# Wide input rows, a residual summed on TensorE, and a reordered start

**Profiler page.** How to read it: one execution, slowest core, us unless ns; L and a number is a source line. 1 busy time by engine, 2 the same in 40 slices (tenths; PEclk the granted TensorE clock), 3 DMA queues, 4 the chain that set the end, 5 groups by cost and what they waited for, 6 DMA issues and landing times.

```text
span 94.0 us, 1396 instructions; the slowest of 8 cores (92.9 to 94.0 us)
## 1 busy us (share of the span) xinstructions
PE 85.6 (91%) x447; PEld 67.3 (72%) x447; DVE 70.7 (75%) x172; ACT 57.3 (61%) x119; POOL 13.1 (14%) x32
## 2 busy tenths in 40 slices
PE   5969994969999799999999999999996999999960
PEld 5968993949996346499964566998453579987830
DVE  5457998977989998797999769689856964646230
ACT  5137995999698994544789586368983322252000
POOL 4020044652030005202200020020002000200000
PEclk9999999999999999999999999999999999999999
DMA  0949999999900790000020000002000002000003
GB/s 2 257 109 334 276 324 284 326 373 299 186 18 3 204 334 20 0 7 0 31 80 0 0 0 0 0 0 112 7 0 0 3 0 112 0 0 0 0 0 112
DMA packets 3192, 8.96 MB, mean 95 GB/s; under 512 B 407, under 2 KB 818, under 8 KB 3186
## 3 DMA queue, kind: packets, MB, share of 16 engines
q1 hardware_dynamic: 2978, 8.09, 26.9%
q0 software_dynamic: 208, 0.80, 4.2%
HBM read 7.04 MB, written 1.05 MB: 86 GB/s over the span
## 4 chain that ended last, share of the span: by engine, by line
PE 61%; DMA 12%; DVE 10%; ACT 8%; SPq 3%; issue 1%; DVEq 0%; ACTq 0%
PE up_ps L362 22%; DMA wd_raw<-w_down 12%; PE down_ps L301 7%; PE down_ps L318 7%; PE down_ps L308 7%; PE hT_ps L335 4%; ACT wd_hi L523 3%; DVE wd_lo L783 3%; DVE nd L701 3%; PE up_ps L384 2%; PE up_ps L378 2%; PE up_ps L375 2%; PE front_ps L246 2%; PE down_ps L283 2%; PE down_ps L271 2%; ACT wd_lo L527 2%
## 5 line engine op out<-in xcount | busy, mean ns | idle before, releaser
L362 PE MATMUL up_ps<-wu_raw,h_all 128*128 128x512 f32 x54 | 25.5, 596 | 0.7 <-ACT h_all L509 0.7
L362 PEld LDWEIGHTS up_ps<-wu_raw,h_all 128*128 128x128 f32 x54 | 9.5, 190 | 7.9 <-issue 6.7
L496 ACT ACTIVATE act_h<-down_ps 128x384 f32<-128x384 f32 x12 | 5.9, 492 | 10.8 <-DVE lg L760 7.6
L318 PE MATMUL down_ps<-wd_lo,n_hi 128*128 128x384 f32 (+1 forms) x48 | 11.4, 345 | 0.0
L301 PE MATMUL down_ps<-wd_hi,n_hi 128*128 128x384 f32 (+1 forms) x48 | 10.8, 349 | 0.0
L308 PE MATMUL down_ps<-wd_hi,n_lo 128*128 128x384 f32 (+1 forms) x48 | 10.4, 338 | 0.0
L701 DVE TENSOR_TENSOR_SCAN nd<-decay_row,nd 128x516 f32<-128x516 f32 x8 | 9.8, 1225 | 0.6 <-ACT nd L466 0.4
L301 PEld LDWEIGHTS down_ps<-wd_hi,n_hi 128*128 128x128 f32 x48 | 8.6, 188 | 1.6 <-issue 1.5
L241 PE MATMUL up_ps<-sm 128*128 128x128 f32 x78 | 9.0, 275 | 0.0
L241 PEld LDWEIGHTS up_ps<-sm 128*128 128x128 f32 x78 | 8.9, 192 | 0.0
L308 PEld LDWEIGHTS down_ps<-wd_hi,n_lo 128*128 128x128 f32 x48 | 8.6, 188 | 0.0
(11 more groups left out here) (102 smaller groups left out, 145.1 us busy)
## 6 DMA issues: line engine op xcount, KB each, us to landing
wu_raw<-w_up SPq DMA_DIRECT2D x3, 768.0 KB, 14.2
wd_raw<-w_down SPq DMA_DIRECT2D x2, 768.0 KB, 12.7
xs<-x SPq DMA_DIRECT2D x4, 256.0 KB, 6.1
cv<-ctx SPq DMA_DIRECT2D x4, 256.0 KB, 6.3
wd_raw<-w_down SPq DMA_DIRECT2D x1, 784.0 KB, 8.3
wd_lo<-wd_raw POOLq DMA_DIRECT2D x1, 768.0 KB, 8.1
out<-xs SPq DMA_DIRECT2D x3, 256.0 KB, 2.0
out<-xs SPq DMA_DIRECT2D x2, 128.0 KB, 1.8
```

Source lines behind the costliest of these rows:

```text
L318: nc.tensor.matmul(acc, n_hi[:, c, :], wd_at(wd_lo, g, c), start=False, stop=False)
L362: mm = nc.tensor.matmul(up_ps[:, :], h_all[:, i, :], wu_raw[:, i, :], start=(i == 0), stop=(i == NH - 1))
L496: nc.scalar.activation(act_h[:, g, :, :].rearrange("p i b -> p (i b)"), down_ps[:, g, at:at + GROUP_H], ACT.Gelu).then_inc(gelu_done, 1)
```

**Timings so far.**

- measured: 95.56 us, median of 3 (95.15 to 95.77)
- the profiled execution: 95.94 us; span of its slowest core 94.0 us, cores 92.9 to 94.0
- granted TensorE clock: 0.994 to 1.000 on all cores
- busy: PE 91%, DVE 75%, ACT 61%, POOL 14% of the span
- chain that ended last: PE 61%, DMA 12%, DVE 10%, ACT 8%
- DMA: 8.96 MB in 3,192 packets; 284 of them under 512 B by 34 us

**Computes.**

```python
def wkv(time_decay, u, k, v):          # scan over T = 256 steps
    w = -jnp.exp(time_decay)
    def step(carry, kv_t):
        aa, bb, pp = carry; kt, vt = kv_t
        ww = u + kt; q = jnp.maximum(pp, ww)
        e1, e2 = jnp.exp(pp - q), jnp.exp(ww - q)
        y_t = (e1 * aa + e2 * vt) / (e1 * bb + e2)
        ww2 = pp + w; q2 = jnp.maximum(ww2, kt)
        e1b, e2b = jnp.exp(ww2 - q2), jnp.exp(kt - q2)
        return (e1b * aa + e2b * vt, e1b * bb + e2b, q2), y_t
    ...
x = x + jnp.tanh(g_xattn[0]) * wkv(decay, first, layernorm(x), ctx)      # x: 16 x 256 x 512
n = layernorm(x)
logits = n @ gate_w.T                                                    # 8 experts, top 2 of them
combine = renormalized softmax weights of the top 2
h = gelu(einsum('td,ebd->teb', n, wd) + bd) * combine[:, :, None]        # 8 x 128
out = einsum('teb,edb->td', h, wu) + combine @ bu + gelu(n @ ws_d.T + bs_d) @ ws_u.T + bs_u
x = x + jnp.tanh(g_ffn[0]) * out
```

**Modification.** Each core's x, constants and ctx come as one array of wide rows (x0, constants, ctx0, then x and ctx of each later tile side by side), so seven loads become four, x and ctx of a tile land together, and the order of the weight loads against them differs. The first tile's x + tanh(g) y is summed in PSUM by TensorE (x times the identity, then y times the identity scaled by tanh(g)), and its statistics, norm and transposes go by halves; ScalarE copies the sum to SBUF later. tanh comes from exp on ScalarE and a few small operations of GpSimd, which drops one table load. GpSimd also takes the shifts of tiles 1 to 3 and tile 1's product of ctx and k. On ScalarE the first n_hi goes ahead of two weight splits; on VectorE the statistics of tiles 1 and 2 stand elsewhere. In tile 2 one up matmul goes behind the transposes of h's last group. TensorE does the low part of the normed rows directly behind the high part of each group, so in tile 0 it comes ahead of the next group's.

```diff
@@ loads (SyncE)
-            load_x(0)
-            sp.dma_start(sm[:, :], smalls).then_inc(small_in, 16)
-            load_ctx(0)
-            load_x(1)
-            load_ctx(1)
+            sp.dma_start(xs(0), rows[:, 0:C]).then_inc(x0_in, 16)
+            at = slice(AT_SMALL, AT_CTX[0] + C)
+            sp.dma_start(row[:, at], rows[:, at]).then_inc(small_in, 16)
+            load_rows(1)
+            load_down(0)
             sp.dma_start(bd_raw[:, :], bias_down).then_inc(bd_in, 16)
-            load_down(0)
-            load_x(2)
             load_down(2)
             load_down(1)
+            load_rows(2)
             sp.dma_start(bu_raw[:, :], bias_up).then_inc(bu_in, 16)
-            load_ctx(2)
@@ TensorE
+            def place_x0():
+                pe.wait_ge(x0_in, 16)
+                for h in range(2):
+                    nc.tensor.matmul(x1_half(h), ident, xs(0, h * C // 2, (h + 1) * C // 2), start=True, stop=False)
+            def add_y0(h):
+                pe.wait_ge(identg_done, 1)
+                pe.wait_ge(y_done, h + 1)
+                for i in range(2):
+                    last = nc.tensor.matmul(hT_ps[:, h, i * P:(i + 1) * P], nd[:, 0, 2 * h + i, 0, 0:P], identg[:, :],
+                                            start=False, stop=(i == 1))
+                last.then_inc(yT_done, 1)
...
             transpose_first()
-            keep_warm(26)
-            transpose_y(0)
-            keep_warm(13)
-            transpose_normed(0)
+            place_x0()
+            keep_warm(20)
             transpose_front(1)
+            add_y0(0)
+            add_y0(1)
+            keep_warm(7)
+            transpose_normed0(0)
+            transpose_normed0(1)
             down_high(0, 0)
+            down_rest(0, 0)
             down_high(0, 1)
             down_low(0, 0)
+            down_rest(0, 1)
             down_low(0, 1)
             down_high(0, 2)
+            down_rest(0, 2)
             down_low(0, 2)
...
-                    up_plain(t, 5)
+                    if t + 2 < NT:
+                        up_plain(t, 5)
                     transpose_shares(t)
                     transpose_h(t, 2)
                     if t + 2 < NT:
                         transpose_front(t + 2)
+                    else:
+                        up_plain(t, 5)
@@ ScalarE
+            def keep_x1():
+                act.wait_ge(yT_done, 2)
+                for h in range(2):
+                    nc.scalar.activation(xs(0, h * C // 2, (h + 1) * C // 2), x1_half(h),
+                                         ACT.Copy).then_inc(x1_act_done, 1)
...
-            nc.scalar.activation(th2[:, :], sm[:, O_GX:O_GX + 2], ACT.Tanh).then_inc(tanh_done, 1)
-            nc.scalar.preload_act_table_set(LN_EXP)
-            act.wait_ge(tanh_done, 1)
-            for k, f in enumerate((-1.0, 0.5)):
-                nc.scalar.activation(tg[:, k:k + 1], th2[:, k:k + 1], ACT.Copy, scale=f).then_inc(tg_done, 1)
+            exp_k(1)
+            down_high(0, 0)
             reciprocals(0, 0)
+            act.wait_ge(tg_step, 4)
+            nc.scalar.activation(identg[:, :], ident, ACT.Copy, scale=tg[:, 0:1]).then_inc(identg_done, 1)
...
-            down_high(0, 0)
             reciprocals(0, 1)
+            down_negate(2, 0)
+            down_negate(2, 1)
             down_high(0, 1)
             down_high(2, 0)
-            down_negate(2, 0)
+            down_high(1, 0)
+            norm_hi(0)
+            down_high(1, 1)
             down_high(2, 1)
-            down_negate(2, 1)
-            exp_k(1)
-            down_high(1, 0)
-            down_high(1, 1)
-            norm_hi(0)
+            keep_x1()
             nc.scalar.preload_act_table_set(GELU_TANH)
@@ VectorE
             measure1(1)
+            merge1(1)
             scan(0, 0)
...
-            merge1(1)
-            residual(0)
             stats2(0)
-            shift1(1)
-            measure1(2)
+            down_low(0, 1)
             norm(0)
-            weigh_ctx(1)
-            merge1(2)
-            down_low(0, 1)
+            down_low(0, 2)
             norm_lo(0)
-            down_low(0, 2)
             down_low(0, 3)
...
             scan(1, 0)
+            measure1(2)
+            merge1(2)
             present(1, 0)
-            shift1(2)
@@ GpSimd
             rstd1(0)
+            gates()
+            rstd1(1)
+            shift1(1)
...
+            Q.tensor_tensor(cv(1), cv(1), pk[:, 1, :], ALU.mult).then_inc(pv_pool_done, 1)
```

More of the change, by code:

```diff
@@ L32, with build @@
 O_IOTA = O_GX + 2
-N_SMALL = O_IOTA + NE
-def build(nc, x, ctx, smalls, bias_up, bias_down, w_down, w_up, out):
+N_SMALL = 160
+AT_X = [0] + [C + N_SMALL + C + 2 * C * (t - 1) for t in range(1, NT)]
+AT_SMALL = C
+AT_CTX = [C + N_SMALL] + [AT_X[t] + C for t in range(1, NT)]
+ROW = C + N_SMALL + C + 2 * C * (NT - 1)
+def build(nc, rows, bias_up, bias_down, w_down, w_up, out):
     F32, F32R, U32 = mybir.dt.float32, mybir.dt.float32r, mybir.dt.uint32
@@ L39, in build @@
     ALU = mybir.AluOpType
-    EXP_TANH, LN_EXP, GELU_TANH = "exp_and_others", "natural_log_exp_and_others", "gelu_and_others"
-    x_d = x.rearrange("(t p) c -> t p c", p=P)
-    ctx_d = ctx.rearrange("(t p) c -> t p c", p=P)
+    LN_EXP, GELU_TANH = "natural_log_exp_and_others", "gelu_and_others"
     out_d = out.rearrange("(t p) c -> t p c", p=P)
@@ L69, in build @@
         pm = sb("pm", [P, P], F32R)
-        sm = sb("sm", [P, N_SMALL])
-        xs = sb("xs", [P, NT, C])
+        row = sb("row", [P, ROW])
         pk = sb("pk", [P, NT, C])
-        cv = sb("cv", [P, NT, C])
+        identg = sb("identg", [P, P])
         nd = sb("nd", [P, 2, NC, 2, SLOT])
@@ L108, in build, with xs, cv, x1_half @@
         up_ps = ps("up_ps", [P, C])
+        sm = row[:, AT_SMALL:AT_SMALL + N_SMALL]
         ident = sm[:, O_ID:O_ID + P]
         iota = sm[:, O_IOTA:O_IOTA + NE]
+        def xs(t, a=0, b=C):
+            return row[:, AT_X[t] + a:AT_X[t] + b]
+        def cv(t, a=0, b=C):
+            return row[:, AT_CTX[t] + a:AT_CTX[t] + b]
+        def x1_half(h):
+            return hT_ps[:, h, 0:C // 2]
+        def normT_half(h):
+            return down_ps[:, NG - 1 - h, 0:C // 2]
         def wd_at(w, g, c):
@@ L153, in low_to @@
             return NG * (t - SPLIT_UP) + g + 1
-        small_in, bu_in, bd_in = sem("small_in"), sem("bu_in"), sem("bd_in")
-        x_in = [sem(f"x_in{t}") for t in range(NT)]
-        ctx_in = [sem(f"ctx_in{t}") for t in range(NT)]
+        x0_in, small_in, bu_in, bd_in = sem("x0_in"), sem("small_in"), sem("bu_in"), sem("bd_in")
+        rows_in = [sem(f"rows_in{t}") for t in range(1, NT)]
         wd_in = [sem(f"wd_in{g}") for g in range(NG)]
@@ L194, in _, with load_rows @@
         def _(sp):
[L195 to L199, removed]
+            def load_rows(t):
+                at = slice(AT_X[t], AT_X[t] + 2 * C)
+                sp.dma_start(row[:, at], rows[:, at]).then_inc(rows_in[t - 1], 16)
             def load_down(g):
@@ L225, in _ @@
             load_up(2)
-            load_x(3)
-            load_ctx(3)
+            load_rows(3)
             for t in range(NT):
@@ L243, in front_part @@
             def front_part(t, half, k):
-                src = (cv, pk)[k]
                 for c in (2 * half, 2 * half + 1):
-                    last = nc.tensor.transpose(front_ps[:, c, k, :], src[:, t, c * P:(c + 1) * P], ident)
+                    src = pk[:, t, c * P:(c + 1) * P] if k == 1 else cv(t, c * P, (c + 1) * P)
+                    last = nc.tensor.transpose(front_ps[:, c, k, :], src, ident)
                 return last
@@ L257, in transpose_front @@
             def transpose_front(t):
-                pe.wait_ge(pv_done, parts_to(t))
+                if t == 1:
+                    pe.wait_ge(pv_pool_done, 1)
+                else:
+                    pe.wait_ge(pv_done, t + 1)
                 for half in range(2):
@@ L272, in transpose_y, with transpose_normed0 @@
                 last.then_inc(yT_done, 1)
+            def transpose_normed0(h):
+                pe.wait_ge(norm_done, h + 1)
+                for i in range(2):
+                    c = 2 * h + i
+                    last = nc.tensor.transpose(down_ps[:, NG - 1 - h, i * P:(i + 1) * P], normed[:, c * P:(c + 1) * P],
+                                               ident)
+                last.then_inc(normT_done, 1)
             def transpose_normed(t):
-                pe.wait_ge(norm_done, t + 1)
-                if t >= 1:
-                    pe.wait_ge(gelu_done, NG * (t - 1) + 3)
+                pe.wait_ge(norm_done, parts_to(t))
+                pe.wait_ge(gelu_done, NG * (t - 1) + 3)
                 for c in range(NC):
@@ L292, in down_high @@
                     pe.wait_ge(gate_step, GS * (t - 1) + 1)
[L293 to L296, removed]
+                if g == 1 and t >= 1:
+                    pe.wait_ge(x1_done, t)
+                if g == 2 or (g == 1 and t == 0):
+                    pe.wait_ge(n_lo_done, parts_to(t))
```

(121 more changed lines are left out.)

39 lines of the change are left out of this document (16 added, 23 removed).

**Effect.** New time over old: 1.043, so slower.

The changed kernel takes 99.7 us (median, 99.3 to 107.8) against 95.46 us of the kernel before in the same series: a ratio of 1.043, 95% interval 1.038 to 1.048. (The 107.8 us run had two cores at a granted clock of 0.83 and 0.85 and is left out of the ratio.)

A forecast was written before the change was run, and what follows sets the result against it. TensorE, almost gapless from first down to last up matmul, was taken as the bound, so gains must start ahead of it. 0.2 to 0.4 plus 0.4, about 0.7 us of 95.56, gave 94.8 us, 8 times in 10 93.8 to 96.0.

The forecast's parts named there:

- n_hi is held up by ScalarE's weight splits, and will come near 19.6 us, TensorE 1.7 us earlier: Ahead of the first down matmul: n_hi, moved before two splits, comes near 19.6 us, not 21.11; TensorE starts 1.7 us earlier.
- Ahead of the first gelu ScalarE itself becomes the late one: Before the first gelu: ScalarE's remaining work puts it at 25.0 us against 25.45, so most of the gain doesn't pass.
- The third tile's statistics will lengthen VectorE's way to h's last group: Behind the shares: statistics, 0.69 us plus 0.3 for the merge, let the product at 31.93 us move 0.2 us at most.
- One up matmul fills part of TensorE's 0.73 us wait in the third tile: Third tile: one up matmul fills 0.43 of TensorE's 0.73 us wait for h_all.
- The strongest way to a slower time: Tiles 0 and 1: late wide transfer, statistics before the first scan, GpSimd's product ahead of y; 96.4 us, slower 0.12.

**Why the prediction was wrong.**

The prediction was 94.8 us, 93.8 to 96.0; the kernel took 99.7.

**The main cause.** The change puts the second tile's front ahead of the first tile's y on every engine, and the first down matmul of the kernel hangs on that y. Each engine works its list in order, so y waits for work it doesn't need. With that work put back behind y, and x of the second tile loaded by itself again, the kernel took 95.92 us (ratio 1.008 to the kernel before), the rest of the change left in: 3.5 of the 4.3 per cent are this. It has four parts, which don't simply add:

- *The wide transfer.* The second tile's statistics and their merge, ahead of the first scan on VectorE, wait for x and ctx to land together. They start at 9.18 us, not 8.26, and the scan at 10.30 us, not 8.87. With x loaded first, all else as changed, it started at 8.68 us and the time was 98.04 us, 1.6% of the kernel before less.
- *TensorE's standstill and its clock.* The second tile's transposes stand ahead of the matmuls that add y and need GpSimd's product. TensorE stood 4.4 us on the slowest core and came back at a granted clock of 0.50; the sum of y ended 2.5 us after y. With the sum put ahead of those transposes and 16 more dummy matmuls before it, the clock stayed at 1.00, the sum ended 0.8 us after y, and the time was 97.98 us. It is the clock that costs: a core of the changed kernel that kept 1.00 also had the sum 0.8 us after y, in the changed order, and its first down matmul 1.46 us earlier than a core with the same y at half clock.
- *VectorE beside GpSimd.* GpSimd's product (16.16 to 17.43 us) and an operation of y's quotient fell together: 1.52 us for what takes 0.42. With the product on VectorE after the norm as well, y came 1.1 us sooner after the first scan and the time was 97.10 us. The Trainium skill, "SBUF — State Buffer", section "Who interferes with whom", says that a VectorE instruction with two inputs in SBUF contends with a GpSimd instruction that reads SBUF. The trace agrees: VectorE's operation started 0.04 us behind GpSimd's and ended 0.29 us after it.
- *The early exp and merge.* The second tile's exp waited 2.9 us on ScalarE for a shift that GpSimd made from late statistics, with the reciprocals of the first tile behind it: 13.92 us where the kernel before had 11.73. VectorE was busy most of that time and waited 0.30 us for them. With exp, merge and shift back as well, y came 0.4 us sooner after the first scan and the time was 96.51 us, though that run held the sum back 1.36 us with its own dummy matmuls.

So of the 2.88 us that y lost, 1.43 lie ahead of the first scan, 1.1 are the contention with GpSimd, and about 0.35 are the early exp. GpSimd's product met the quotient, and kept TensorE standing so long, for a reason that isn't the second tile's: it stood 2.6 us behind the low part of the down bias, which waits for ScalarE, where its high part comes behind the early exp and the first reciprocals. Whether a product ahead of the bias would have spared both costs isn't shown.

**Step by step.**

*"n_hi is held up by ScalarE's weight splits, and will come near 19.6 us, TensorE 1.7 us earlier."* This step failed. The first half is a true reading of the slowest core before, where n_hi was at 21.11 us. The forecast priced the removal of that wait and took y's time as it was. n_hi came at 24.18 us, after 4.48 us in which ScalarE was idle, and the first down matmul at 24.70, not near 19.9. And where y did come in time (sum at 16.69 us, all of the second tile's front put back), n_hi was at 20.04 us, held by GpSimd's reciprocal root and by a norm that takes 1.00 us in halves and 0.55 whole, and the first down matmul started at 21.46 us against 21.61. The 1.7 us of earlier TensorE that the forecast began with were in none of the kernels run.

*"Ahead of the first gelu ScalarE itself becomes the late one."* Right. The forecast had 5.1 us from the first down matmul to that gelu (19.9 to 25.0); it took 4.98, against 3.84 before, and without a wait for VectorE. The shares, which wait for ScalarE's tanh, came 5.61 us after the first down matmul and not 5.06. This part of the loss the prediction saw.

*"The third tile's statistics will lengthen VectorE's way to h's last group."* From the shares to that product it is 6.04 us in the changed kernel and 5.26 before: 0.78 longer, and TensorE waited 1.41 us there where it had waited 0.48. The direction and the size are right; that an earlier start is lost there can't be judged, since there was no earlier start.

*"One up matmul fills part of TensorE's 0.73 us wait in the third tile."* The wait is gone, and the stretch from the transposes of y to the next tile's first down matmul shrank from 6.69 us (69.28 to 75.97) to 5.89 (73.70 to 79.59). Right, and larger than the 0.43 forecast.

*The strongest way to a slower time.* It named the late transfer, the statistics ahead of the first scan and GpSimd's product ahead of y, and gave 96.4 us. That is what happened; its size was the mistake. Its 1 us for the transfer was good (the statistics started 0.92 us later), but the merge behind them made it 1.43 on the scan. 96.4 leaves next to nothing for the rest: it has no term for the half clock, the operation blocked beside GpSimd and the exp that waits for its shift. It got 12% where it should have led.

**What stays open.** The last 0.8%, with all put back, lies ahead of the first down matmul as far as the traces show. The slowest cores of the two profiled executions span 94.0 and 93.8 us and hide it, because the kernel before was profiled in an execution of 95.94 us, above all its others (95.0 to 95.84). Over the executions timed together with the kernel with all put back, the median core spans 93.0 us before and 93.6 with all put back. In the profiles the median core starts the first down matmul at 20.92 and 21.41 us, 0.49 later, and takes no longer from there to the end. y is 0.35 us later, n_hi is 0.43 us earlier, but from n_hi to that matmul it is 1.42 us and no longer 0.50, since the second tile's transposes now end later than n_hi. Which part of the change each of these comes from no run shows. A trial with the third tile's statistics ahead of the shares took 0.2 us off, within the noise, and only moved them.

**What to carry to other kernels.**

When work for the next tile is pulled forward, follow its whole chain to the engine where it stands ahead of the current tile's work: what counts is when its last input arrives there, not how much time it takes. Other work in the lists of the engines that make that input, like the bias here, is part of the chain. One wait that is taken off the critical path gives only as much as the next one on it allows, so price that one before the first. Before joining two loads, ask which half is needed first, and by whom.

**What the runs showed of the hardware.**

- Joined transfers did not land sooner. With x and ctx of the second tile in one 512 KB transfer VectorE waited for it until 9.18, 8.95, 9.47 and 8.36 us in four kernels with the same order of loads; with x alone in 256 KB, behind the same two transfers, the statistics started without a wait at 7.55 and 8.02 us. Over all cores it was 8.43 to 9.18 us in the changed kernel and 7.30 to 7.72 us with x alone.
- A tiny GpSimd operation can be slow beside a scan. The reciprocal root of 128 x 1 values takes 0.56 us in the first tile and 1.52 us where it starts 0.06 us behind a VectorE scan of 1.23 us; with the third tile's statistics ahead of the shares it took 1.49 us for that tile, again beside a scan.
- After a standstill of 4.4 us TensorE's granted clock was 0.50 through 17 to 21 us and 0.58 on average in 21 to 24 us, though it was busy from 17.49 us on; two matmuls of the second tile's transposes took 0.63 us there, and 0.38 us on the core of the same execution that was at 1.00. The length of the wait alone didn't decide: with x of the second tile loaded first, two cores of one execution waited 2.40 and 2.39 us, and one came back at 0.50, the other at 1.00.
- The norm from SBUF took 0.55 us for 512 columns; from PSUM, in two halves, 1.00 us.
